# Layer 3 of a four-layer graph kernel: rows of 24 later edge groups gathered in the logits' stage, stored in edge order, loaded back in the scatter

## The diff under test

The groups at ring positions 7, 9, 11 and 13 of each of the last six trips of 14 groups (24 of 98 groups) are gathered in the logits' stage, right after groups 0 to 6, into the ring laps 7 to 13 in turn. POOL stores each as a block of 128 x 4 KB (512 KB) in a new DRAM tensor, two groups behind the gather, and then gathers groups 7 to 13 into their laps. In the scatter SP loads the 24 blocks back with one plain DMA each, when the lap is free by the same rule as before; POOL gathers the 60 other later groups. DVE waits on one semaphore more in the four laps.

```diff
--- before.py
+++ after.py
@@ -57,6 +57,7 @@
 TURNS = -(-(EP // CHUNKS // P) // 4)
 ARENA = 9472
 LAPS = 14
+EARLY = (7, 9, 11, 13)
 TRIP = 14
 TRIPS = NG // TRIP
 FINE = 16
@@ -69,7 +70,7 @@
 WIDE = 512
 EPS = 1e-5
 SLOPE = 0.2
-assert NG % TRIP == 0 and TRIP % LAPS == 0 and TRIP % 2 == 0 and EP % (CHUNKS * P) == 0 and N <= NL * P
+assert NG % TRIP == 0 and TRIP == LAPS and TRIP % 2 == 0 and EP % (CHUNKS * P) == 0 and N <= NL * P
 assert TURN * FINE * 2 == 2 * P and BODY % TURN == 0 and 0 < REST < TURN // 2 and REST % 2 == 0 and FINE * 2 * NG >= N and COUNTS <= 512
 assert NG % 2 == 0 and NW % 2 == 0 and N <= PAD_NODE < NP
 
@@ -2520,12 +2521,19 @@
             sem(n) for n in ("weighed", "near_set", "small_set", "scattered", "slots_set", "fold_set", "folded", "added",
                              "x_hot", "x_used", "x_added", "turn"))
         arrived = [sem(f"arrived{u}") for u in range(LAPS)]
+        back = [sem(f"back{u}") for u in range(LAPS)]
+        early_out = [sem(f"early_out{u}") for u in range(LAPS)]
+        OWN, SPARE = LAPS // 2, LAPS - LAPS // 2
+        early = [LAPS * it + u for it in range(1, TRIPS) for u in EARLY]
+        passes = [len(range(lap - OWN, len(early), SPARE)) if lap >= OWN else 0 for lap in range(LAPS)]
         own_in = sem("own_in")
         block = ctx.enter_context(nc.Block())
         logits = st.logits[:].rearrange("p (w c) -> p w c", w=NW)
 
         @block.sync
         def _(sp):
+            for lap in EARLY:
+                sp.sem_inc(back[lap], 16)
             sp.wait_ge(built, 1)
             sp.dma_start(st.at_rows.rearrange("(w p) f -> p w f", p=P), at_node[:]).then_inc(at_stored, 16)
             for a in range(HEADS):
@@ -2571,6 +2579,11 @@
             sp.wait_ge(turned_out, 2 * TURNS)
             sp.dma_start(arena[:, 0:NL * D].rearrange("p (w f) -> p w f", w=NL), st.gat_rows.rearrange("(w p) f -> p w f", p=P)
                          ).then_inc(own_in, 16)
+            for lap in range(OWN, LAPS):
+                sp.wait_ge(early_out[lap], 16 * passes[lap])
+            for n, g in enumerate(early):
+                sp.wait_ge(folded, g - LAPS + 3)
+                sp.dma_start(rings[g % LAPS].rearrange("p k f -> p (k f)"), st.early_rows[n, :, :]).then_inc(back[g % LAPS], 16)
             sp.wait_ge(own_in, 16)
 
         @block.gpsimd
@@ -2591,13 +2604,37 @@
                     pool.wait_ge(wide_out, 16 * t + 16)
                     pool.sem_inc(turn, 1)
                 pool.sem_inc(wide_done, 1)
-            for t in range(NT):
-                g = t // GROUP
-                if g >= LAPS and t % GROUP == 0:
+            def gather_group(g, lap):
+                for k in range(GROUP):
+                    pool.indirect_dma_start(rings[lap][:, k, :], None, st.gat_rows,
+                                            bass.IndirectOffsetOnAxis(ap=st.src[:, GROUP * g + k:GROUP * g + k + 1], axis=0)
+                                            ).then_inc(arrived[lap], 16)
+
+            def put_away(n):
+
+                lap = OWN + n % SPARE
+                pool.wait_ge(arrived[lap], 16 * GROUP * (n // SPARE + 1))
+                pool.dma_start(st.early_rows[n, :, :], rings[lap].rearrange("p k f -> p (k f)")).then_inc(early_out[lap], 16)
+
+            for g in range(OWN):
+                gather_group(g, g)
+            for n, g in enumerate(early):
+                lap = OWN + n % SPARE
+                if n >= SPARE:
+                    pool.wait_ge(early_out[lap], 16 * (n // SPARE))
+                gather_group(g, lap)
+                if n >= 2:
+                    put_away(n - 2)
+            put_away(len(early) - 2)
+            put_away(len(early) - 1)
+            for g in range(OWN, NG):
+                if g in early:
+                    continue
+                if g < LAPS:
+                    pool.wait_ge(early_out[g], 16 * passes[g])
+                else:
                     pool.wait_ge(folded, g - LAPS + 3)
-                pool.indirect_dma_start(rings[g % LAPS][:, t % GROUP, :], None, st.gat_rows,
-                                        bass.IndirectOffsetOnAxis(ap=st.src[:, t:t + 1], axis=0)
-                                        ).then_inc(arrived[g % LAPS], 16)
+                gather_group(g, g % LAPS)
 
         @block.scalar
         def _(act):
@@ -2880,7 +2917,11 @@
             def weigh(it, u):
                 g = TRIP * it + u
                 lap = u % LAPS
-                dve.wait_ge(arrived[lap], 16 * GROUP * (TRIP // LAPS * it + u // LAPS) + 16 * GROUP)
+                if lap in EARLY:
+                    dve.wait_ge(arrived[lap], 16 * GROUP * (passes[lap] + 1))
+                    dve.wait_ge(back[lap], 16 * it + 16)
+                else:
+                    dve.wait_ge(arrived[lap], 16 * GROUP * it + 16 * GROUP * (passes[lap] + 1))
                 dve.sem_inc(turn, 1)
                 value = rings[lap].rearrange("p k (a c) -> p k a c", a=HEADS)
                 dve.tensor_tensor(value, value, weights[:, bass.ds(g * GROUP, GROUP), 0:HEADS].unsqueeze(3).broadcast_to(
@@ -3156,6 +3197,7 @@
         st.is_heavy, st.heavy_i = sb("is_heavy", [1, 1]), sb("heavy_i", [1, 1], I32)
         message_group_tables(nc, st, ctx)
         st.gat_rows = nc.dram_tensor("attention_table", [NL * P, D], F32, kind="Internal").ap()
+        st.early_rows = nc.dram_tensor("attention_early_table", [len(EARLY) * (TRIPS - 1), P, GROUP * D], F32, kind="Internal").ap()
         st.at_rows = rows("attention_node_table", 3 * HEADS)
         st.row_bytes = nc.dram_tensor("edge_byte_table", [NG, 3 * GROUP * P], U8, kind="Internal").ap()
         st.run_start = nc.dram_tensor("run_start_table", [EP], F32, kind="Internal").ap()
```

## What the kernel has to compute

```python
h = (x @ W).reshape(N, HEADS, OUT_CH)
a_src = jnp.einsum('nhc,hc->nh', h, att_src)
a_dst = jnp.einsum('nhc,hc->nh', h, att_dst)
e = a_src[src] + a_dst[dst]
e = jnp.where(e >= 0, e, NEG_SLOPE * e)
e_max = jax.ops.segment_max(e, dst, num_segments=N)
e_exp = jnp.exp(e - e_max[dst])
denom = jax.ops.segment_sum(e_exp, dst, num_segments=N)
alpha = e_exp / denom[dst]
msgs = h[src] * alpha[:, :, None]
out = jax.ops.segment_sum(msgs, dst, num_segments=N)
```

## The kernel as it stood

| what | before |
|---|---|
| time, median of 3 (lowest to highest) | 3248.55 us (3244.77 to 3251.34) |
| the profiled execution, time / span | 3240.28 us / 3238.8 us |
| mean granted clock of PE | 0.843 of full speed |
| PE busy / DVE busy | 2527.4 us (78%) / 1764.9 us (54%) |
| ACT busy / POOL busy | 958.3 us (30%) / 1257.4 us (39%) |
| moved by DMA | 434.69 MB, mean 134 GB/s |

### One profiled run, no edit

The page is one execution under the profiler, slowest core; times in us unless marked ns, Lnnn a source line. Parts: engine busy times, 40 slices in busy tenths (PEclk is TensorE's granted clock), DMA queues, the critical chain, the costliest instruction groups (busy, mean ns, idle before and its releaser), DMA issues. The chain is left out here.

```text
span 3238.8 us, 53034 instructions
## 1 busy us (share of the span) xinstructions
PE 2527.4 (78%) x11615; PEld 1232.2 (38%) x11675; DVE 1764.9 (54%) x4817; ACT 958.3 (30%) x2100; POOL 1257.4 (39%) x1243
## 2 busy tenths in 40 slices
PE   5999966767659999998699999989958945644440
PEld 2444422222226666653233333358842212322220
DVE  3444476777764232221288888844446766644447
ACT  1222145555542110002255555533210002111114
POOL 0000067777740000001267777721108005777770
PEclk9999967777769999999899999999989975555555
DMA  4444534444442222323588888820027533333331
GB/s 142 165 165 165 208 122 136 144 140 144 133 133 72 72 82 82 102 72 121 194 261 263 263 263 264 264 77 1 1 58 214 134 82 104 92 100 99 99 98 41
DMA packets 190209, 434.69 MB, mean 134 GB/s; under 512 B 50620, under 2 KB 90563, under 8 KB 186580
## 3 DMA queue, kind: packets, MB, share of 16 engines
q0 software_dynamic: 69056, 205.60, 21.4%
q1 hardware_dynamic: 109748, 163.93, 15.8%
q10 hardware_dynamic: 11104, 61.94, 4.7%
HBM read 332.09 MB, written 99.25 MB: 133 GB/s over the span
## 5 line engine op out<-in xcount | busy, mean ns | idle before, releaser
L1641 POOL DMA_INDIRECT l2e_from_src<-message_src_table,src x392 | 378.9, 967 | 275.1 <-POOLq L1637 104.0
L730 POOL DMA_INDIRECT l_ring<-relation_table,src_type x392 | 393.8, 1005 | 127.1 <-issue 80.0
L1815 PE MATMUL l2e_edge_sum<-l2e_w_mix,l2e_mix 128*128 128x512 f32 x776 | 360.7, 608 | 27.1 <-DVE l2e_mix L1680 25.8
L408 PE MATMUL rel_pair<-rel_weights,rel_x_t 128*128 128x512 f32 x832 | 360.0, 596 | 21.7 <-DMA rel_x_t<-in_x_t 21.7
L2598 POOL DMA_INDIRECT l3a_near_ring<-attention_table,src x196 | 212.3, 1083 | 304.6 <-PE l3a_bank L2758 181.7
L1650 ACT ACTIVATE l2e_hidden<-l2e_hidden 128x512 f32<-128x512 f32 x392 | 242.3, 630 | 251.6 <-DVE l2e_hidden L1721 249.4
L1721 DVE TENSOR_TENSOR l2e_hidden<-l2e_edge_sum,l2e_from_src 128x512 f32<-128x512 f32 x392 | 256.3, 687 | 9.7 <-PE l2e_edge_sum L1815 3.5
L408 PEld LDWEIGHTS rel_pair<-rel_weights,rel_x_t 128*128 128x128 f32 x832 | 159.0, 191 | 221.9 <-issue 221.9
L1815 PEld LDWEIGHTS l2e_edge_sum<-l2e_w_mix,l2e_mix 128*128 128x128 f32 x776 | 140.3, 190 | 248.6 <-issue 155.2
L1512 POOL MEMSET acc<- 128x13312 f32 x1 | 11.2, 11192 | 528.0 <-POOLq L1030 528.0
L2598 POOL DMA_INDIRECT acc<-attention_table,src x168 | 188.3, 1121 | 51.2 <-issue 51.2
(11 more groups left out here) (438 smaller groups left out, 4267.8 us busy)
## 6 DMA issues: line engine op xcount, KB each, us to landing
relation_table<-acc ACTq DMA_DIRECT2D x26, 2048.0 KB, 6.5
l_few_counts<-adjacency_table SPq DMA_DIRECT2D x50, 416.0 KB, 3.2
adjacency_table<-l_counts SPq DMA_DIRECT2D x25, 800.0 KB
l_few_counts<-adjacency_table SPq DMA_DIRECT2D x50, 384.0 KB, 3.8
l3a_row_bytes<-edge_byte_table SPq DMA_DIRECT2D x98, 192.0 KB, 3.4
l2e_dst_all<-dst_by_group_table SPq DMA_DIRECT2D x98, 128.0 KB
l2e_mix<-in_edge_attr_t SPq DMA_DIRECT2D x98, 128.0 KB
l2e_w_mix<-message_dst_table SPq DMA_DIRECT2D x98, 128.0 KB
```

The costliest lines, as they stand in the source:

```text
L408: last = pe.matmul(banks[b][:], x_t[:, h, k, :], st.rel_weights[:, b, :, k, :], start=(k == 0), stop=(k == KC - 1))
L730: pool.indirect_dma_start(ring[:, t % RING, :], None, st.rel_rows, bass.IndirectOffsetOnAxis(ap=st.src_type[:, t:t + 1], axis=0)).then_inc ...
L1641: pool.indirect_dma_start(from_src[:, k, :], None, st.src_rows, bass.IndirectOffsetOnAxis(ap=st.src[:, t:t + 1], axis=0)).then_inc(src_in[ ...
L1815: pe.matmul(edge_sum[k][:], mix[:, h, k * P:(k + 1) * P], w_mix[:, h, :], start=True, stop=True).then_inc(attr_summed, 1)
```

## On the chip

Faster: a run takes 2.4% less time than it did.

The change made the kernel faster: 3167.17 us (3164.96 to 3169.28) against 3246.66 us (3243.75 to 3251.34) beside it (four executions each; the 3248.55 us above is the median of three of them), a ratio of 0.9756 with an interval of 0.9741 to 0.9771. That is 79.5 us. 3190 us had been predicted, in a range of 3165 to 3228: the measured time lies 2 us inside its lower end.

A forecast was written before the change was run, and what follows sets the result against it. The prediction took POOL's gathers to bound the last 60 groups or so of the scatter. 80 us gained there less 22 us paid in the logits' stage saves about 58 us, giving 3190 us, range 3165 to 3228.

The forecast's parts named there:

- Two paces in the scatter: Scatter: 4.0 us a group while rows gathered ahead last, then about 5.5 us, set by POOL's gathers at 5.3 us.
- 80 us gained in the scatter: Scatter: about 59 groups at 5.3 to 5.5 us become 4.0 us each, worth some 80 us.
- POOL just keeps up: Scatter: in a trip of 14 POOL gathers 10 groups, 53 us, against 56 us for the loop without waits.
- The early work needs 250 to 290 us of POOL and just fits: Logits' stage: 38 groups' gathers and 24 stores need about 250 to 290 us, nearly all the time until the scatter.
- 15 to 30 us lost in the logits' stage: Logits' stage: gathers slow PE by 14%; spread over the other 110 us, with 12 MB of stores, 15 to 30 us.
- The step that failed: Logits' stage: PE's 194 matmuls in 70 us beside gathers, against 322 in 100 us after them, taken as 14% slower.
- The net of 58 us: Whole kernel: 80 us gained in the scatter less 22 us paid in the logits' stage, about 58 us saved.
- The rival: Logits' stage: saturated DMA engines delay index bytes and POOL enters the scatter late; about 3270 us, chance of slower 0.07.

## Afterwards

### Why the prediction was right, and where it was off

**The main cause.** In the scatter, the stage that multiplies each group's gathered rows by their weights and sums them, POOL's indirect DMAs were the bound: each kept POOL for 1.056 us in the mean and 0.3 us passed until the next, so a group of four cost 5.3 us, while the loop of PE, ACT and DVE that uses the rows needs 3.9 us. Taking 24 of the 84 groups behind the first 14 from POOL (and gathering them in the logits' stage before it, where POOL was idle) cut the scatter from 464.3 to 378.5 us. With plain loads in place of 24 groups' gathers, and no early work at all, the kernel took 3159.3 us against 3245.3 us, 86.0 us less: that is the entire gain. With the bytes of each gather halved and the number of gathers kept, it took 3232.9 us, only 12.4 us less, while the DMA traffic fell from 99 to 52 GB/s. So the bound was POOL's work for the gathers and not the bytes. Whether that work goes by instructions or by rows no run tells: every gather had 128 rows.

**Two paces in the scatter, 4.0 us a group for the loop and 5.3 us for POOL: right.** The loop without waits was read from the first groups, whose rows had been gathered ahead. The change and the runs with 24 and with 36 groups loaded plainly gave 376.8 to 378.5 us for 97 steps, 3.9 us a group.

**80 us gained in the scatter: right, 86 measured.** The loop was taken as 4.0 us a group and was 3.9, which over some 59 groups is the 6 us.

**POOL just keeps up, 53 us for the 40 gathers of a trip of 14 groups against 56 us of the loop: not quite.** The gathers grew longer after the change, 1.157 and 1.093 us in the mean on the two main parts of the ring, where they had been 1.062 and 1.047. With the 0.3 us between them a trip of 40 is about 57 us, and the loop's 14 groups take 55. POOL waited for a free place in the ring once, for 0.3 us; it lived on the lead of the 14 groups gathered ahead, and its last gather began at 3055.5 us, 31 us ahead of the last group's slots. That was enough: with plain loads and no early work, 36 groups off POOL gave 3158.6 us and 24 gave 3159.3, though POOL then waited 71 us for free places. More groups moved this way would bring nothing.

**The early work needs 250 to 290 us of POOL and just fits: right.** The gathers of the 38 groups ran from 2427.3 to 2709.3 us, 282 us, and the scatter's first slots were moved at 2707.7 us.

**15 to 30 us lost in the logits' stage: wrong, this is the term that failed.** Some 6 to 10 us were lost: the change took 7.9 us more than its scatter part alone (6.5 us when each is set against the kernel before that ran beside it), and the early work alone, without its use, added 9.5 us (6 to 13). The step that failed read 194 matmuls in 70 us beside the gathers and 322 in 100 us after them as a price of the gathers, 14%. The stretch began at 2430 us, where PE, which waited 26.0 us for the first one-hot rows, did not start before 2437 us, and it was granted 0.66 of its clock (2420 to 2450 us, 32 matmuls in 30 us). From 2450 us on PE made 163 matmuls in 50 us beside the gathers and 162 without most of them. With the stores added and DMA at 0.90 busy and 268 GB/s it made 161, always 50.00 of 50 us busy at full clock. The index bytes of eight groups are loaded ahead, and that covered the longer landing (a median of 4.2 us instead of 3.4 us). Only the very first of these loads was slowed: from SP's start of them to DVE's first use passed 10.8 us before and 10.9 us after, but 6.9 us in the run with halved gathers, which began only when these loads had been started. That is a price of gathers that both kernels pay, not of the early ones added. What was lost lies mostly behind the stage: DVE's first scan waited 17.5 us for the logit rows instead of 12.3 us, while gathers and stores were in flight (17.6 us in the run with the early work alone, 11.7 us in the one with plain loads alone). Nothing covers this wait.

**The net of 58 us was too small** by the two sizes: 6 us more gained and about 14 us less paid make 78, and 79.5 were measured. Both errors went the same way, so the time came out at the edge of the range. The rival, that saturated DMA engines hold up the index bytes all through the stage, fell on the same rows: the engines were 0.90 busy, and PE did not slow down.

### What to carry to other kernels

Where GpSimd's indirect DMAs set the pace of a stage, count GpSimd's time for the gathers, not the bytes: do some of them in an earlier stage in which GpSimd idles, store the rows in the order of use, and load them with a few large plain DMAs from another engine; stop when the loop of the other engines is the bound. Here the extra traffic was free under a stage whose loads ran eight groups ahead, and it was paid at the first load behind it that nothing covers. Before a rate is taken from a stretch of a trace as the price of what runs beside it, cut the stretch finer: here the start of a stage, with PE idle at first and then at a low granted clock, was taken for a slow rate.

### What the runs showed of the hardware

A gather on GpSimd is held up by some of DVE's instructions. In the kernel after, the stretch with the scans shows it (start, duration, engine), POOL's view first, then DVE's:

```profile
2657.29 4.08 POOL L2609 DMA_INDIRECT acc<-attention_table,src  x1 [0.30 <-issue]
2661.67 0.94 POOL L2609 DMA_INDIRECT acc<-attention_table,src  x1 [0.30 <-issue]
2662.92 0.95 POOL L2609 DMA_INDIRECT acc<-attention_table,src  x1 [0.30 <-issue]
2664.17 4.39 POOL L2609 DMA_INDIRECT acc<-attention_table,src  x1 [0.30 <-issue]
2668.87 3.62 POOL L2609 DMA_INDIRECT acc<-attention_table,src  x1 [0.30 <-issue]
```

```profile
2656.73 3.89 DVE L2887 TENSOR_TENSOR_SCAN acc<-acc,l_arena 112x1792 f32<-112x1792 f32 x1 [17.51 <-DMA l_arena<-edge_logit_table]
...
2663.86 3.95 DVE L2889 TENSOR_TENSOR_SCAN acc<-acc,l3a_starts,l_arena 112x1792 f32<-112x1792 f32 x1
2667.85 3.89 DVE L2890 TENSOR_TENSOR_SCAN l_arena<-l_arena,acc 112x1792 f32<-112x1792 f32 x1
```

The scans end at 2660.62, 2667.81 and 2671.74 us, and the three long gathers end at 2661.37, 2668.56 and 2672.49 us, each 0.75 us later; the gathers between the scans take 0.94 us. In the scatter it is DVE's multiply of 1.23 us:

```profile
2948.89 1.23 DVE L2927 TENSOR_TENSOR l3a_near_ring<-l3a_near_ring,l3a_weights 128x1024 f32<-128x1024 f32 x1
2948.96 1.97 POOL L2609 DMA_INDIRECT l3a_near_ring<-attention_table,src  x1 [0.30 <-issue]
```

It ends at 2950.12 us and the gather at 2950.93 us, 0.81 us later. This is the rule and not a single case: in the scatter of the kernel before, 96 of 335 gathers took over 0.97 us, and 94 of these ended 0.81 to 0.84 us after a multiply. The other 239 took 0.948 us in the mean, so of the 5.3 us of a group four undisturbed gathers are 5.0 us. It also accounts for the longer gathers after the change, as nearly the same number of multiplies (98 in all) now falls on 240 gathers and not on 336. In the logits' stage the building of the one-hot rows (0.75 us) does the same: 22 gathers of the kernel before end 0.81 or 0.82 us after one.

The Trainium skill, "SBUF — State Buffer", section "SBUF: two separate sides", says that DVE and GpSimd share a pair of ports under an exclusive lock that is held for a whole instruction while the other "fully blocks"; a DVE operation with two SBUF inputs takes part in it only against a GpSimd operation that reads SBUF. The ends of the gathers beside the multiplies and scans agree with such a lock. That the issue of a gather, whose row numbers lie in SBUF, counts as such a read is not shown by itself: no run here changed the DVE operation.

The 24 plain loads were started by SP, at 0.32 us each, and POOL's instructions had no part in them. The Trainium skill, "DMA: Bandwidth & Descriptors", section "SWDGE vs HWDGE vs iDMA", gives the same division: GpSimd's DMAs have their descriptors computed by software there, those of SP are made by hardware. The runs agree as far as they go: a gather took POOL nearly the same time with half the bytes (0.942 us undisturbed instead of 0.948), and the plain loads took it none.
